# A decoder block on one core: pieces of norm, gate and weight work placed elsewhere in the instruction order

**Profile.** One profiled execution on the slowest core, in us unless ns is written; L12 is line 12 of the kernel. 1 busy time (PEld: TensorE's weight loads), 2 busy tenths in 40 slices (PEclk: granted clock), 3 DMA queues, 4 the chain that ended last, 5 costly groups with the idle time before them and its releaser, 6 DMA issues.

```text
span 861.5 us, 12247 instructions
## 1 busy us (share of the span) xinstructions
PE 791.7 (92%) x4799; PEld 666.7 (77%) x4799; DVE 387.4 (45%) x658; ACT 349.6 (41%) x912; POOL 342.4 (40%) x305
## 2 busy tenths in 40 slices
PE   4998979899898886879799999999999999999998
PEld 3778857676676664668689888988888899889896
DVE  4576764656657667625623223223222332232222
ACT  3533467676676776745304114113131141131120
POOL 4924645665765755715505207006033060070000
PEclk9999989999999999999899999999999999999999
DMA  9421010110010110162020030210210211300002
GB/s 307 187 97 37 2 37 1 38 39 5 35 37 2 49 50 1 51 196 86 15 99 34 1 132 15 89 59 1 98 49 1 99 50 41 106 1 1 1 1 86
DMA packets 20473, 48.08 MB, mean 56 GB/s; under 512 B 2000, under 2 KB 2512, under 8 KB 19648
## 3 DMA queue, kind: packets, MB, share of 16 engines
q1 hardware_dynamic: 20416, 47.31, 16.5%
HBM read 43.61 MB, written 1.84 MB: 53 GB/s over the span
## 4 chain that ended last, share of the span: by engine, by line
PE 72%; DVE 13%; ACT 8%; issue 4%; DMA 2%; POOL 0%; SPq 0%; ACTq 0%; DVEq 0%
PE ps L240 23%; PE ps L242 22%; PE ps L241 22%; ACT prob L837 5%; DVE nmax L1177 2%; PE ps L530 2%; PE ps L514 2%; DMA X<-in_x 2%; DVE ctx_lo L1009 2%; PE ps L546 1%; DVE stats L1021 1%; ACT KR L730 1%; DVE KR L1072 1%; DVE pt L1188 1%; DVE QF L1088 0%
## 5 line engine op out<-in xcount | busy, mean ns | idle before, releaser
L1499 POOL TENSOR_TENSOR eg_lo<-eg_raw,eg_hi 128x512 fp32r<-128x512 f32 x32 | 43.2, 1377 | 248.6 <-ACT eg_hi L706 248.6
L837 ACT ACTIVATE prob<-ps,nmax 112x257 f32<-112x257 f32 (+1 forms) x256 | 103.4, 428 | 68.9 <-DVE nmax L1177 68.9
L1283 DVE TENSOR_TENSOR hf<-silu,ps 128x448 f32<-128x448 f32 x64 | 39.7, 621 | 188.1 <-PE ps L242 176.9
L1488 POOL TENSOR_TENSOR prob<-prob,prec 112x1028 f32<-112x1028 f32 x64 | 91.2, 1447 | 38.1 <-DVE prec L1182 37.7
L706 ACT ACTIVATE h_hi<-hf 128x448 fp32r<-128x448 f32 x64 | 37.1, 580 | 167.8 <-DVE hf L1283 139.4
L960 ACT ACTIVATE silu<-ps 128x448 f32<-128x448 f32 x64 | 34.3, 537 | 165.5 <-PE ps L242 165.4
L240 PE MATMUL ps<-xt_hi,eg_hi 128*128 128x448 f32 x256 | 95.0, 371 | 6.1 <-DVE hf L1283 6.1
L240 PE MATMUL ps<-xt_hi,eu_hi 128*128 128x448 f32 x256 | 94.6, 369 | 1.2 <-POOL eu_lo L1499 1.2
L242 PE MATMUL ps<-xt_hi,eg_lo 128*128 128x448 f32 x256 | 94.7, 370 | 0.0
L241 PE MATMUL ps<-xt_lo,eg_hi 128*128 128x448 f32 x256 | 94.6, 369 | 0.0
L241 PE MATMUL ps<-xt_lo,eu_hi 128*128 128x448 f32 x256 | 94.0, 367 | 0.0
(11 more groups left out here) (234 smaller groups left out, 1666.2 us busy)
## 6 DMA issues: line engine op xcount, KB each, us to landing
eg_raw<-in_wg SPq DMA_DIRECT2D x8, 1024.0 KB, 5.4
eu_raw<-in_wu SPq DMA_DIRECT2D x8, 1024.0 KB, 6.1
ed_raw<-in_wd SPq DMA_DIRECT2D x8, 1024.0 KB, 5.4
ctx_raw<-in_ctxT SPq DMA_DIRECT2D x8, 768.0 KB, 4.5
txt_raw<-in_ctx_txt SPq DMA_DIRECT2D x2, 944.0 KB, 11.0
X<-in_x SPq DMA_DIRECT2D x1, 1792.0 KB, 13.5
out<-acc SPq DMA_DIRECT2D x7, 256.0 KB, 2.0
wk_raw<-in_wkT SPq DMA_DIRECT2D x1, 1024.0 KB, 5.0
```

The lines of the kernel that those rows point to most:

```text
L837: act.activation(prob[g][:, r, k0:k1], ps[0:S, r, k0:k1], ACT.Exp, bias=nmax[:, g, r, kind:kind + 1], accum_out=psums[:, g, r, kind:kind + ...
L1283: dve.tensor_tensor(hf[n % 2][:], silu[n % 2][:], ps[:, unit_banks(e, part, c)[1], 0:HALF], ALU.mult)\
L1488: pool.tensor_tensor(p, p, prec[:, g, :, kind:kind + 1].to_broadcast([S, R, k1 - k0]), ALU.mult)\
L1499: pool.tensor_tensor(lo[e % 2][:, c0:c1, :], raw[e % 2][:, c0:c1, :], f(w[e % 2][:, c0:c1, :]), ALU.subtract)\
```

**Old kernel.**

| | before |
|---|---|
| median of three runs | 867.44 us |
| profiled execution | 863.21 us, span 861.5 us |
| TensorE busy | 791.7 us (92%) |
| VectorE busy | 387.4 us (45%) |
| ScalarE busy | 349.6 us (41%) |
| GpSimd busy | 342.4 us (40%) |
| mean granted TensorE clock | 0.984 |

**Reference program.**

```python
x = x + attn(layernorm(x))               # the kernel computes the mean over the tokens, then Wkv and Wo
# cross attention, 16 heads of 32; context of 257 image and 118 text tokens
q = rms_norm(linear(x, q_w, q_b), norm_q_w)
k = rms_norm(linear(ctx_txt, k_w, k_b), norm_k_w);  v = linear(ctx_txt, v_w, v_b)
k_img = rms_norm(linear(ctx_img, k_img_w, k_img_b), norm_k_img_w);  v_img = linear(ctx_img, v_img_w, v_img_b)
x = x + linear(attention(q, k, v) + attention(q, k_img, v_img), o_w, o_b)    # with q, k, v of layernorm(x)
# eight experts, each over all tokens
weights = golden_weights(x, Wr, temperature)       # sigmoid, zones, a fallback on the two best, normalised
h = silu(x @ Wg[e]) * (x @ Wu[e])
x = x + sum_e weights[:, e] * (h @ Wd[e])                                     # with x here layernorm(x)
```

**Modification.**

- The first loads (wk and the first text tile) come in two halves, each split and multiplied on its own. The second text tile is split before the statistics of x. wki_lo and rep move from VectorE to GpSimd, the text squares there behind three remainders.
- The first scores are issued between the query blocks of the second half and need only their own block of QF. VectorE takes the first maxima between the norms of q. The square sum, root and norm of the second half go into iterations 0 to 13 of the loop; buffers for them are placed anew.
- The key root moves ahead of the exponentials in its iteration, the key refinement from the second iteration of a sequence to the first.
- At the end, the gate and up weights of the first expert are split in earlier iterations, the first gate product goes into iteration 30, the logits of the first half behind the last output projection, the last layer norm ahead of the first gates. The token weights are computed in four pieces between gates.

```diff
+QSTEP = 8
-STEPS += ... + [(("lg", 0), ("t2", 5))]
+STEPS += ... + [(None, ("t2", 5))]
...
# SyncE
-            sp.dma_start(wk_raw[:], wkT).then_inc(d_wk, 16)
-            sp.dma_start(txt_raw[0][:], ctx_txt[0]).then_inc(d_txt[0], 16)
+            for j in range(2):
+                k = slice(2 * j, 2 * j + 2)
+                sp.dma_start(wk_raw[:, k, :], wkT[:, k, :]).then_inc(d_wk[j], 16)
+                sp.dma_start(txt_raw[0][:, k, :], ctx_txt[0][:, k, :]).then_inc(d_first[j], 16)
...
# TensorE: first scores, loop
-                if g == 0:
-                    pe.wait_ge(q_fin, C if b < B // 2 else 2 * C)
+                if b % (B // 2) == 0:
+                    pe.wait_ge(q_fin, C * (b // (B // 2)) + g + 1)
...
+            queries(1, 0)
+            queries(1, 1)
+            scores(0)
+            queries(1, 2)
+            queries(1, 3)
+            scores(1)
+            values(1, 1)
+            values(1, 2)
+            for n in range(N):
+                if n:
+                    pv(n - 1)
+                turn(n, 0)
+                turn(n, 1)
+                if n + 2 < N:
+                    scores(n + 2)
+                dense(STEPS[n][0])
+                turn(n, 2)
+                dense(STEPS[n][1])
+                if n == QSTEP:
+                    query_sums(1)
+                if n == N - 2:
+                    first_product(0, 0, 0, False)
...
# ScalarE, iteration n
                 turned(n, 1)
+                if g == 0 and b and b < B - 1:
+                    key_root(b + 1)
+                if n == QSTEP + 1:
+                    query_root(1)
...
-                if g == 0 and b and b < B - 1:
-                    key_root(b + 1)
...
+                elif n == N - 4:
+                    split_e(0, 0, 2, C)
+                elif n == N - 3 or n == N - 2:
+                    split_e(0, 1, 2 * (n - N + 3), 2 * (n - N + 3) + 2)
...
# VectorE: the start
+            dve.wait_ge(txt_hi_done, 3)
+            lo(txt_lo[1][:], txt_raw[1][:], txt_hi[1][:]).then_inc(txt_lo_done, 1)
             dve.wait_ge(d_x, 16)
             ln_sums(range(B))
...
-            lo(wki_lo[:], wki_raw[:], wki_hi[:]).then_inc(wki_lo_done, 1)
...
# VectorE: ahead of the loop
             q_mean(0)
-            q_norm(0)
-            ctx_rest(2)
-            key_refine(1)
+            q_refine(0)
+            q_norm(0, 0)
+            q_norm(0, 1)
             maxima(0)
+            q_norm(0, 2)
+            q_norm(0, 3)
+            key_refine(1)
+            reciprocals(0)
+            maxima(1)
+            ctx_rest(2)
             key_norm(1, 0)
             key_norm(1, 1)
-            q_mean(1)
-            reciprocals(0)
-            maxima(1)
...
# VectorE, iteration n
+                if n == QSTEP + 2:
+                    q_refine(1)
+                if n - QSTEP - 2 in range(C):
+                    q_norm(1, n - QSTEP - 2)
                 if b and b < B - 1:
-                    if g == 1:
+                    if g == 0:
                         key_refine(b + 1)
+                    elif g == 1:
                         key_norm(b + 1, 0)
                         key_norm(b + 1, 1)
...
# VectorE, first expert
             gate_up(0, 1, 0)
+            token_zones()
+            gate_up(0, 1, 1)
+            token_ranks()
+            gate_up(0, 1, 2)
+            token_fallback()
+            gate_up(0, 1, 3)
             token_weights()
-            for c in range(1, FC):
-                gate_up(0, 1, c)
```

More of the change, by code:

```diff
@@ L53 @@
 UNITS += [(f"k{c}", 1) for c in range(C)] + [("q", 0, c) for c in range(C)]
-UNITS += [("v0", 1), ("s", 1), ("qs", 0)] + [("q", 1, c) for c in range(C)] + [("v1", 1), ("v2", 1), ("qs", 1)]
+UNITS += [("v0", 1), ("s", 1), ("qs", 0)] + [("q", 1, c) for c in range(C)] + [("v1", 1), ("v2", 1)]
+QSTEP = 8
 STEPS = [((u, b), (v, b)) for b in range(2, B - 1) for u, v in (("k0", "k1"), ("v0", "k2"), ("v1", "k3"), ("v2", "s"))]
 STEPS += [((u, B - 1), (v, B - 1)) for u, v in (("k0", "k1"), ("k2", "k3"), ("v0", "s"), ("v1", "v2"))]
-STEPS += [(None, ("o", 0)), (("o", 1), None)] + [(("o", b), ("t2", b - 2)) for b in range(2, 7)] + [(("lg", 0), ("t2", 5))]
+STEPS += [(None, ("o", 0)), (("o", 1), None)] + [(("o", b), ("t2", b - 2)) for b in range(2, 7)] + [(None, ("t2", 5))]
 for i, units in enumerate(STEPS):
@@ L61 @@
     UNITS += [u for u in units if u]
-UNITS += [("pv", N - 1), ("t2", 6), ("o", 7), ("t2", 7), ("lg", 1), ("tl",)]
+    UNITS += [("qs", 1)] if i == QSTEP else []
+UNITS += [("pv", N - 1), ("t2", 6), ("o", 7), ("lg", 0), ("t2", 7), ("lg", 1), ("tl",)]
 AT = {u: i for i, u in enumerate(UNITS)}
@@ L95, in sem, with in4 @@
             return ctx.enter_context(nc.semaphore(name))
+        def in4(t):
+            return t.rearrange("p (c n) -> p c n", c=C)
         ident = at("ident", 0, [P, P])
@@ L140, in decoder @@
         ctx_hi, ctx_lo, ctx_raw = zip(*(pair(f"ctx{i}", A7 + 49152 + 12288 * i, [P, C, CKEYS]) for i in range(2)))
-        last_hi, last_lo, last_raw = pair("last", A7 + 73728, [P, C, P])
+        last_hi, last_lo, last_raw = pair("last", A5 + 4096, [P, C, P])
         wk_hi, wk_lo, wk_raw = pair("wk", A3, [P, C, D])
@@ L158, in decoder @@
         ob_sb = at("ob_sb", 2496, [S, D])
[L159 to L163, removed]
+        wq_hi, wq_lo, wq_raw = zip(pair("wq0", A4 + 6016, [P, C - 1, D]), pair("wq1", A7 + 73728, [P, 1, D]))
+        xt1_hi, xt1_lo = (at(f"xt1_{n}", A4 + 18304 + 7168 * i, [P, C, HALF], F32R) for i, n in enumerate(("hi", "lo")))
+        xn1 = [at(f"xn1_{i}", A4 + 2048 * i, [S, D]) for i in range(2)]
+        qsq, qsum = ([at(f"{n}{h}", o + 1792 * i, [P, HALF]) for h, o in enumerate((A2 + 12032, A7 + 73728))]
+                     for i, n in enumerate(("qsq", "qsum")))
+        qx, qr0, qa = ([in4(at(f"{n}0", A3 + 12288 + 1792 * i, [P, HALF])[:])] for i, n in enumerate(("qx", "qr0", "qa")))
+        qx += [KX[:, :, 0, 0:S]]
+        qr0 += [KX[:, :, 1, 0:S]]
+        qa += [in4(qsq[1][:])]
         wo_hi, wo_lo, wo_raw = pair("wo", A7, [P, C, D])
@@ L187, in decoder @@
         ps = ctx.enter_context(nc.psum_tensor("ps", [P, 8, 512], F32))
-        (d_wk, d_x, d_small, d_attn, d_wki, d_wvi, d_wv, d_last, d_wq, d_ob, d_wo, d_acc, d_out, d_wr) = (
-            sem(n) for n in ("d_wk", "d_x", "d_small", "d_attn", "d_wki", "d_wvi", "d_wv", "d_last", "d_wq", "d_ob",
+        (d_x, d_small, d_attn, d_wki, d_wvi, d_wv, d_last, d_wq, d_ob, d_wo, d_acc, d_out, d_wr) = (
+            sem(n) for n in ("d_x", "d_small", "d_attn", "d_wki", "d_wvi", "d_wv", "d_last", "d_wq", "d_ob",
                              "d_wo", "d_acc", "d_out", "d_wr"))
-        d_txt = [sem(f"d_txt{t}") for t in range(2)]
+        d_wk, d_first = ([sem(f"{n}{j}") for j in range(2)] for n in ("d_wk", "d_first"))
+        d_txt = sem("d_txt")
         d_ctx = [sem(f"d_ctx{i}") for i in range(2)]
@@ L286, in _ @@
             sp.wait_ge(fill_mm, AT["kt", 1, 3] + 1)
-            sp.dma_start(wq_raw[:], wqT).then_inc(d_wq, 16)
+            sp.dma_start(wq_raw[0][:], wqT[:, 0:C - 1, :]).then_inc(d_wq, 16)
+            sp.dma_start(wq_raw[1][:], wqT[:, C - 1:C, :]).then_inc(d_wq, 16)
             sp.wait_ge(attn_mm, 1)
@@ L363, in ktxt @@
                 o = begin(("kt", t, c))
-                if c == 0:
-                    pe.wait_ge(wk_lo_done, 1)
-                    pe.wait_ge(txt_lo_done, t + 1)
+                if t:
+                    pe.wait_ge(txt_lo_done, 3)
                 for k in range(C):
@@ L410, in broadcast @@
                 pe.matmul(ps[0:S, b % 4, :], sel[:, b, :], o4_lo[:, :], start=False, stop=True).then_inc(broadcast_mm, 1)
-            for c in range(C):
+            for c in range(2):
+                begin(("kt", 0, c))
+            for j in range(2):
+                pe.wait_ge(wk_lo_done, j + 1)
+                pe.wait_ge(txt_lo_done, j + 1)
+                for c in range(2):
+                    for k in range(2 * j, 2 * j + 2):
+                        mm = mm3(pe, ps[:, bank(("kt", 0, c)), 0:TXTN], wk_hi[:, k, c * P:(c + 1) * P],
+                                 wk_lo[:, k, c * P:(c + 1) * P], txt_hi[0][:, k, :], txt_lo[0][:, k, :], k == 0, k == C - 1)
+                    if j:
+                        mm.then_inc(fill_mm, 1)
+            for c in range(2, C):
                 ktxt(0, c)
             ktxt(1, 0)
+            ktxt(1, 1)
             pe.wait_ge(ln0_done, 1)
@@ L425, in _ @@
             mm.then_inc(sums_mm, 1)
-            ktxt(1, 1)
+            ktxt(1, 2)
             pe.wait_ge(mean_done, 1)
@@ L431, in _ @@
             mm.then_inc(turned_mean_mm, 1)
-            ktxt(1, 2)
+            ktxt(1, 3)
             pe.wait_ge(turned_mean_done, 1)
@@ L437, in _ @@
             mm.then_inc(mean_v_mm, 1)
-            ktxt(1, 3)
+            keys(0, 0)
             pe.wait_ge(mean_v_done, 1)
@@ L444, in _ @@
             mm.then_inc(heads_mm, 1)
-            keys(0, 0)
+            keys(0, 1)
             pe.wait_ge(heads_done, 1)
```

(157 more changed lines are left out.)

44 lines of the change are left out of this document (16 added, 28 removed).

**After the run.** Run time went down by 3.1%.

The change takes the kernel from 865.97 to 839.36 us (medians of four runs each), 26.6 us less; the ratio is 0.9688 with a 95% interval of 0.9646 to 0.973. The profiled execution after took 839.23 us.

A forecast was written before the change was run, and what follows sets the result against it. TensorE, busy 92% of the span, was taken to bound most of the kernel; gains of 2 + 6 + 3 + 5 + 6 = 22 us gave 845 us, range 831 to 859 us.

The forecast's parts named there:

- the loop: Attention loop: key refinement gets an iteration of its own, against it the norm of q's second half; 3 us gained.
- the first scores: Ahead of the loop: scores need one QF, first maxima come before split and refinement; 6 us gained.
- the start: Kernel start: halved loads let TensorE's first product begin some 3 us sooner, part given back on VectorE; 2 us gained.
- the hand-over: From loop to experts: up weights split earlier, logits behind the last turns; 5 of 5.46 us gained.
- the token weights: Experts' part: four pieces between gates free most of the 6.1 us wait for hf and slow products after; 6 us.
- q's second norm in the loop: Attention loop: norm of q's second half enters VectorE's work, set against the refinement's gain; 3 us gained remains.
- the late statistics of x: Kernel start: VectorE splits the second context tile first, giving back part of the gain; as a risk, 5 us delay.
- The strongest way to be slower: Early key root and q's norm lengthen loop's chain some 15 us, late statistics delay start 5; near 876 us.

**Why the prediction was right, and where its terms were wrong.**

The forecast was 845 us (831 to 859) from a sum of 22 us; 839.36 us and 26.6 us were measured. The total held, in good part by luck: by the stretches of the two profiles the loop gained 8.6 us more and the first scores 4.1 us more than forecast, while the start came out 6.6 us, the hand-over 1.5 us and the token weights 2.6 us worse, and these misses nearly cancel.

- **The main cause: the key refinement moved one iteration earlier.** The prediction gave the loop 3 us as a better spread of VectorE's work; 11.6 us were measured (243.0 to 231.4). Moved alone in the old kernel, key root and refinement brought 17.1 us (866.47 to 849.4), and the loop fell to 228.8 us; with the refinement alone put back, the changed kernel took 856.81 us, and with both back 856.42 us. The term was mis-sized because it was read as load on VectorE and not as a wait of TensorE: scores of a new sequence wait for its first key norm, which stood behind the refinement in VectorE's order. The old trace has that wait as 11.8 us in six pieces before the scores, put down to no releaser ("issue"), which the prediction did not count; each piece ends 0.10 to 0.11 us after the first pair of key norms. After the change 0.6 us are left, and with the refinement put back 10.4 us in five pieces.
- **TensorE's clock is part of the size.** The granted clock over the loop was 0.97 in the old kernel, 0.99 in the changed one, 0.98 with the move alone and 0.96 with the refinement put back. The share not granted, times the loop, is an estimate of the most that this can have cost directly: some 3 of the 14.2 us that the move alone took from the old loop, and some 8 of the 16.7 us that putting the refinement back added. In the old loop three of the five stretches at the lower level (a granted clock of 0.50, 1.2 of 2.4 GHz) begin during or within 1.5 us behind such a wait of the scores (at 168.7, 199.4 and 325.7 us). The prediction had no term for it, and no run separates it from the waits.
- **Not shorter steps in its stead.** The refinement's steps were also shorter in the new loop (medians 0.64, 0.61 and 0.62 us, against 0.85, 1.30 and 0.85). But with the refinement put back they took 0.55, 0.88 and 0.55, sum 2.0 against 3.0 in the old kernel, and the wait was back all the same, with a loop of 248.1 us. The place brings the loss back even with the shorter steps.
- **q's second norm in the loop.** The prediction set it against the gain. The loop of the full change took 231.4 us and that of the old kernel with the move alone 228.8 us, so in these two profiled executions all the other edits of the loop together cost 2.6 us. No run took q's norm out by itself.
- **The start: wrong in sign.** The prediction counted 2 us gained and mentioned the late statistics of x, yet priced them below the gain; 4.6 us were lost. The first product did start 2.5 us sooner. But with the second text tile split ahead of the statistics, these began 8.0 us later (23.74 against 15.72), ScalarE's root and the copy behind it came late with them, and TensorE waited 7.8 us for a bank, after which its matmuls took 0.39 instead of 0.21 us. With that one split put behind the statistics the kernel took 830.65 us, 8.7 us less, and the start was 1.1 us shorter than in the old kernel instead of 4.6 longer. The step that failed followed VectorE's work and left out ScalarE's order, where the root stands ahead of the copy that frees the bank.
- **First scores: right in kind, larger in size.** Forecast 6, measured 10.1 us up to the first reciprocals. With VectorE's old order alone put back the kernel took 843.56 us, 4.2 more, so the order that the prediction counted is part of the gain. A part that it left out: the four norms of q, the remainder and the refinement took 10.2 us in the old kernel, beside GpSimd's squares of q's second half, and 5.9 us in that same order with these squares coming later and GpSimd idle. The first maxima of that run came 4.5 us sooner after the query sums than in the old kernel.
- **Hand-over to the experts.** TensorE's busy time in the 20 us that begin 2 us behind the last reciprocals of the loop rose from 14.54 to 19.12 us as forecast, but the stretch got shorter by 3.5 us and not 5: the granted clock was 0.92 in these 20 us and 0.96 in the whole stretch of 42.2 us. In two other runs, with the second text tile split behind the statistics and with VectorE's old order ahead of the loop, the same stretch ran at a granted clock of 1.00 and took 40.9 and 40.8 us, 4.8 and 4.9 less than in the old kernel. So the term's size was about right at the full clock. No run took apart which of the hand-over's edits brought it.
- **Token weights.** Forecast 6, measured 3.4 us: the 6.1 us wait for hf went, and 3.3 us for the accumulator came, since the last piece of the weights now ends just ahead of the first addition (409.00 + 0.22, then 409.25). With the weights in one piece again, the wait for hf is back at 5.8 us and the stretch 3.0 us longer; in the whole time, 841.84 us, the difference is within the interval.
- **The strongest way to be slower** was a longer loop through the early key root and q's norm. With the root early and the refinement late the kernel took 856.81 us, with both late 856.42: the root costs nothing that shows. The other half of that warning, a start delayed by 5 us through the late statistics, did come about: the start lost 4.6 us.

**What to carry to other kernels.**

In a loop that is pipelined across engines, find for each piece of side work the first consumer on another engine and the iteration in which it asks; work that ends just ahead of a consumer that waits for it is worth trying an iteration earlier, even when the engine that does it is busy less than half the time (VectorE: 45% here). A wait that the profile puts down to "issue", many times at one line, is worth resolving by comparing its end with what ended then on the other engines. And when a piece is moved ahead of another on one engine, follow it through every in-order list behind it, up to the bank or buffer that is released late. When a stretch gets longer or shorter by more than its waits explain, compare its granted clock.

**What the runs showed of the hardware.**

The same refinement step on VectorE depended on what GpSimd did. With GpSimd idle (77.9 to 79.6 us in the kernel before) the three steps took:

```profile
77.90 0.54 DVE L1013 TENSOR_TENSOR ka<-kr 128x376 f32<-128x376 f32 x1
78.47 0.55 DVE L1015 SCALAR_TENSOR_TENSOR ka<-ka,kx 128x376 f32<-128x376 f32 x1
79.06 0.55 DVE L1017 SCALAR_TENSOR_TENSOR ka<-ka,kr 128x376 f32<-128x376 f32 x1
```

Beside GpSimd's addition of the bias and its key squares they took 0.83, 1.51 and 0.85 us (from 257.97 to 261.23 us in the same kernel). The Trainium skill, in "SBUF — State Buffer", section "Who interferes with whom", says that a VectorE instruction with two inputs in SBUF contends with a GpSimd instruction that reads SBUF; the trace agrees, with a factor of 1.5 to 2.7 here.

TensorE's granted clock fell in the changed kernel while the engine stood idle in the 7.8 us wait for KX (22.6 to 30.4 us): at 25.1 us it went from 1.00 to 0.50, the lower of its two levels (1.2 GHz), and at 35.3 us, while matmuls ran, back to 1.00 (2.4 GHz). The matmuls behind the wait took 0.39 us each at the lower level, and 0.21 us each from 35.5 us on; from 20 to 40 us the mean clock was 0.74.
